# Front's q, k and v products as three half-precision products instead of one single-precision product

## What was changed

The weights are scaled by 64 and split by GpSimd once, after the constants have landed, into a float16 high part and a float16 remainder. ScalarE's copy of the transposed rows writes the high part in float16, and VectorE, in a new piece `turned_low` between `branch` and `moments`, writes the remainder from PSUM. Every float32 product becomes three float16 products (high by high, high by low, low by high) into the same PSUM tile. The scales behind it undo the 64.

```diff
+PAIR_PRODUCTS = [(h, ab) for h in range(DH) for ab in ((0, 0), (0, 1), (1, 0))]
-        u2T = m.sb("u2T", [P, DH, CHUNK])
+        u2T = m.sb("u2T", [P, 2, DH, CHUNK], F16)
+        w16 = m.sb("w16", [P, 2, DH, 3 * D], F16)
@@ gpsimd
             pool.memset(vt[:, :, :, HD:HD + 1], 1.0).then_inc(s["vt"], 1)
+            pool.wait_ge(queued["consts"], CONSTS)
+            pool.tensor_scalar(wqkv[:, :, :], wqkv[:, :, :], W_SCALE, None, ALU.mult).then_inc(s["w_scaled"], 1)
+            pool.wait_ge(s["w_scaled"], 1)
+            pool.tensor_copy(w16[:, 0], wqkv[:, :, :]).then_inc(s["w_high"], 1)
+            pool.wait_ge(s["w_high"], 1)
+            pool.tensor_tensor(w16[:, 1], wqkv[:, :, :], w16[:, 0], ALU.subtract).then_inc(s["w_low"], 1)
@@ scalar
-                    act.copy(u2T[:, h], T[h][:, :]).then_inc(s["u2T"], 1)
+                    act.copy(u2T[:, 0, h], T[h][:, :]).then_inc(s["u2T"], 1)
-                    act.activation(parts[:, 0, q], Q[q % 2][:, :], ACT.Copy, scale=QK_SCALE).then_inc(s["hi"], 1)
+                    act.activation(parts[:, 0, q], Q[q % 2][:, :], ACT.Copy, scale=QK_SCALE / W_SCALE).then_inc(s["hi"], 1)
...
@@ vector
+            def turned_low(c, b):
+                ge(dve, s["v"], 2 * c)
+                for h in range(DH):
+                    dve.wait_ge(s["u2T"], DH * c + (h + 1))
+                    dve.tensor_tensor(u2T[:, 1, h], T[h][:, :], u2T[:, 0, h], ALU.subtract).then_inc(s["u2L"], 1)
...
-                     (branch, -1), (moments, -1), (variance, -1), (taps_of(3), 0), (scale, -1), (residue(0), -2),
+                     (branch, -1), (turned_low, -2), (moments, -1), (variance, -1), (taps_of(3), 0), (scale, -1), (residue(0), -2),
@@ tensor
             def qk(q):
-                    pe.wait_ge(s["u2T"], DH * c + DH)
+                    if c == 0 and q == 0:
+                        pe.wait_ge(s["w_low"], 1)
+                    pe.wait_ge(s["u2L"], DH * c + DH)
...
-                    for h in range(DH):
-                        mm = pe.matmul(Q[q % 2][:, :], wqkv[:, h, q * P:(q + 1) * P], u2T[:, h],
-                                       start=(h == 0), stop=(h == DH - 1))
+                    for n, (h, (a, b)) in enumerate(PAIR_PRODUCTS):
+                        mm = pe.matmul(Q[q % 2][:, :], w16[:, a, h, q * P:(q + 1) * P], u2T[:, b, h],
+                                       start=(n == 0), stop=(n == len(PAIR_PRODUCTS) - 1))
...
             def values(j):
-                        for h in range(DH):
-                            mm = pe.matmul(Q[j][:, (t % 2) * D:(t % 2 + 1) * D], u2T[:, h, t * P:(t + 1) * P],
-                                           wqkv[:, h, 2 * D:3 * D], start=(h == 0), stop=(h == DH - 1))
+                        for n, (h, (a, b)) in enumerate(PAIR_PRODUCTS):
+                            mm = pe.matmul(Q[j][:, (t % 2) * D:(t % 2 + 1) * D], u2T[:, b, h, t * P:(t + 1) * P],
+                                           w16[:, a, h, 2 * D:3 * D], start=(n == 0), stop=(n == len(PAIR_PRODUCTS) - 1))
```

More of the change, by code:

```diff
@@ L153, in front_phase @@
             "ut_done gate_conv tap tanh_g tanh_c gated scan proj y ssq z stz mvz a1 sdz a2 r x1 stx mvx "
-            "a3 sdx a4 u2 tr2 u2T qk v hi low vt x1_st u2_st qk_st v_st").split()}
+            "a3 sdx a4 u2 tr2 u2T u2L w_scaled w_high w_low qk v hi low vt x1_st u2_st qk_st v_st").split()}
         x_loaded = (s["x_even"], s["x_odd"])
@@ L314, in work @@
                     act.wait_ge(s["v"], 2 * c + j + 1)
-                    act.copy(vt[:, 2 * j:2 * j + 2, :, 0:HD].rearrange("p t h d -> p (t h) d"),
-                             Q[j][:, :].rearrange("p (n d) -> p n d", d=HD)).then_inc(s["vt"], 1)
+                    act.activation(vt[:, 2 * j:2 * j + 2, :, 0:HD].rearrange("p t h d -> p (t h) d"),
+                                   Q[j][:, :].rearrange("p (n d) -> p n d", d=HD), ACT.Copy, scale=1 / W_SCALE)\
+                       .then_inc(s["vt"], 1)
                 return work
@@ L487, in work @@
                     dve.wait_ge(s["hi"], 4 * c + q + 1)
-                    dve.scalar_tensor_tensor(parts[:, 1, q], Q[q % 2][:, :], QK_SCALE, parts[:, 0, q], ALU.mult,
+                    dve.scalar_tensor_tensor(parts[:, 1, q], Q[q % 2][:, :], QK_SCALE / W_SCALE, parts[:, 0, q], ALU.mult,
                                              ALU.subtract).then_inc(s["low"], 1)
@@ L508, in turn1 @@
             def turn1(c, b):
-                ge(pe, s["u2T"], DH * (c - 4))
+                ge(pe, s["u2L"], DH * (c - 4))
                 ge(pe, s["ut_done"], DH * c)
@@ L514, in turn2 @@
             def turn2(c, b):
-                ge(pe, s["u2T"], DH * c)
+                ge(pe, s["u2L"], DH * c)
                 pe.wait_ge(s["ut_done"], DH * min(CHUNKS, c + 5))
```

## What the kernel has to compute

```python
x = x + _layernorm(_L0_attn_ref(_layernorm(x), ...))     # convolutions, decay scan, projection, norm
x = x + _layernorm(_L0_ffn_ref(_layernorm(x), ...))
# inside _L0_ffn_ref:
    qkv = x @ w_qkv                                      # 4096x256 @ 256x768
    q, k, v = jnp.split(qkv, 3, axis=-1)
    ...                                                  # causal attention, router, experts, norms
```

## The kernel as it stood

| what | value |
|---|---|
| time, median of 3 runs | 2478.77 us (2478.2 to 2481.13) |
| the profiled execution's own time, and its span | 2472.27 us, 2470.2 us |
| granted TensorE clock over the span, as a share of full speed | 0.926 |
| 120 to 150 us: busy TensorE, VectorE, ScalarE, GpSimd | 27.78, 23.70, 18.13, 0.00 us of 30 |
| 210 to 240 us: the same | 28.02, 23.22, 16.13, 0.00 us of 30 |
| granted clock in these two stretches | 1.00, 1.00 |
| one step of the pipeline, by the start of the last k product (118.53 and 150.16 us) | 31.6 us |
| one step later on, by the start of `qk(2)` (177.60 and 208.12 us) | 30.5 us |

### Its profile

One profiled execution on the slowest core, in us unless ns is written; L12 is line 12 of the kernel. 1 busy time (PEld: TensorE's weight loads), 2 busy tenths in 40 slices (PEclk: granted clock), 3 DMA queues, 4 the chain that ended last, 5 costly groups with the idle time before them and its releaser, 6 DMA issues. The chain is left out here.

```text
span 2470.2 us, 50724 instructions
## 1 busy us (share of the span) xinstructions
PE 2129.9 (86%) x19205; PEld 954.7 (39%) x19206; DVE 1865.5 (76%) x2517; ACT 1501.6 (61%) x2105; POOL 625.6 (25%) x745
## 2 busy tenths in 40 slices
PE   7999569899999999999999999999784799999910
PEld 3445312222222222222222222222342689989810
DVE  7877257888889989999999999998775345445465
ACT  5655335676777777877778877778563333333344
POOL 1000121255443334333210000000144333333222
PEclk9999867998999999999999999999896899999965
DMA  3122533424424113311310000001356311111161
GB/s 96 60 82 91 132 72 57 105 86 138 117 82 129 64 64 81 87 64 65 59 70 13 30 17 30 30 25 49 106 162 221 121 47 51 47 47 51 36 223 62
DMA packets 104032, 195.80 MB, mean 79 GB/s; under 512 B 11905, under 2 KB 71812, under 8 KB 101664
## 3 DMA queue, kind: packets, MB, share of 16 engines
q1 hardware_dynamic: 79392, 99.50, 14.9%
q0 software_dynamic: 24448, 93.65, 11.0%
HBM read 91.35 MB, written 101.44 MB: 78 GB/s over the span
## 5 line engine op out<-in xcount | busy, mean ns | idle before, releaser
L1092 ACT ACTIVATE raw<-a_R 128x1024 f32<-128x1024 f32 (+3 forms) x1152 | 1089.7, 953 | 400.1 <-PE a_R L1347 373.2
L1155 DVE TENSOR_REDUCE a_mx<-a_R 128x2 f32<-128x1024 f32 (+1 forms) x1024 | 1188.2, 1204 | 146.5 <-PE a_R L1363 61.0
L1392 PE MATMUL a_O<-raw 128*17 128x256 f32 (+4 forms) x8960 | 698.1, 384 | 26.6 <-ACT raw L1092 17.5
L1363 PE MATMUL a_R<-raw,a_Q 48*128 48x512 f16 (+3 forms) x2304 | 438.4, 377 | 86.5 <-DVE a_mx L1155 24.8
L1347 PE MATMUL a_R<-a_Q,raw 49*128 49x512 f16 (+3 forms) x2304 | 439.6, 378 | 23.1 <-DVE a_mx L1155 16.3
L996 POOL TENSOR_SCALAR_AFFINE_SELECT raw<-raw 128x256 f32<-128x256 f32 x256 | 104.0, 406 | 1033.1 <-ACT raw L1092 1031.3
L1347 PEld LDWEIGHTS a_R<-a_Q,raw 49*128 49x128 f16 x2304 | 111.6, 93 | 494.4 <-issue 243.0
L1581 ACT ACTIVATE e_g<-e_H,k_tri 128x256 f32<-128x256 f32 x312 | 130.6, 470 | 264.5 <-PE e_H L1633 264.5
L1392 PEld LDWEIGHTS a_O<-raw 128*17 128x17 f32 x8960 | 152.2, 96 | 291.9 <-issue 228.5
L1363 PEld LDWEIGHTS a_R<-raw,a_Q 48*128 48x128 f16 x2304 | 112.0, 94 | 278.0 <-ACT raw L1092 160.8
L1633 PE MATMUL e_H<-e_xT,raw 128*128 128x256 f16 x1872 | 211.7, 273 | 0.0
(11 more groups left out here) (224 smaller groups left out, 1652.9 us busy)
## 6 DMA issues: line engine op xcount, KB each, us to landing
places_d<-k_h POOLq DMA_DIRECT2D x45, 780.0 KB, 6.3
k_h<-in_w POOLq DMA_DIRECT2D x16, 1024.0 KB, 6.4
wt_d<-a_parts POOLq DMA_DIRECT2D x16, 1024.0 KB, 4.4
raw<-wt_d SPq DMA_DIRECT2D x16, 1024.0 KB, 15.2
e_x<-places_d SPq DMA_DIRECT2D x39, 260.0 KB, 2.8
qk_d<-f_parts SPq DMA_DIRECT2D x8, 1024.0 KB, 4.5
a_Q<-qk_d SPq DMA_DIRECT2D x48, 128.0 KB, 5.0
raw<-qk_d SPq DMA_DIRECT2D x48, 128.0 KB, 9.3
```

What stands on the lines that cost most here:

```text
L1092: act.activation(Pt[:, n % P_SLOTS, :, c0:], R[:, 2 * slot:2 * slot + 2, c0:], ACT.Exp, scale=HD ** -0.5 / (QK_SCALE * QK_SCALE)).then_inc ...
L1155: dve.tensor_reduce(row.rearrange("p (b a t) -> p b a t", b=2, a=2)[:, :, pr, t], R[:, 2 * slot:2 * slot + 2, 0:width], AX.X, ALU.max).the ...
L1363: mm = pe.matmul(R[:, 2 * slot + b, at:at + width], queries(q)[rows, pair, t * P:(t + 1) * P], Kt[rows, pair, kk * CHUNK:kk * CHUNK + widt ...
L1392: mm = pe.matmul(O[h * VW:h * VW + HD + 1, cols], V[:, kk * TPC + j, g * GROUP + h, :], Pt[:, (2 * step + h // 2) % P_SLOTS, h % 2, cols], ...
```

## Measured

Slower: a run takes 0.53% more time than it did.

The changed kernel takes 2491.99 us (median of 6 runs, 2488.01 to 2494.36), the kernel before 2479.14 us beside it (6 runs, 2474.1 to 2481.13). The ratio is 1.0053, with an interval of 1.0040 to 1.0066: 12.9 us slower. This lies outside the predicted range.

A forecast was written before the change was run, and what follows sets the result against it. Front was taken as bound by a ring of TensorE, VectorE and ScalarE, turning most of TensorE's gain into waiting. Early steps 0.2 us longer and later ones 0.4 us shorter were summed to about 2 us less: 2477 us, range 2468 to 2484.

The forecast's parts named there:

- The split was to be harmless: In front: GpSimd's split of the weights should be done long before the first q product; no cost was given.
- The remainders were to make the gate product some 1 us later: In front's steps: two VectorE remainders ahead of the moments insert 1.4 us, less about 0.4 us from a shorter v product.
- the shorter products to give 0.8 us back: In front's steps: q, k and v products behind the delayed gate product regain about 0.8 us before the ring closes.
- early steps grow by 0.2 us: In front: early steps about 0.2 us longer; later ones, without `scale0` and its rows, about 0.4 us shorter.
- The ring of waits: In front: TensorE, VectorE and ScalarE wait on each other; TensorE stands still 2.22 us every step until ScalarE empties a gate tile.
- The saving of up to 28 us on TensorE: In front: float16 q, k and v products take up to 28 us less TensorE time, 3.5 us a chunk, mostly becoming waiting.
- The way to the other side: In front: TensorE gets nothing back in the ring, all eight steps grow by 1 us, 2487 us; slower had chance 0.15.
- two that cancel: In front's last two steps: the added remainder and the shorter products cancel.
- 2460: Whole kernel: the time it would be near, in us, if TensorE's saving set the time.

The follow-up runs named there:

- the last two kernels: The changed kernel with weights split by ScalarE and VectorE: without the rows' remainders, 2466.39 us; with them and two idle products a full step, 2473.36 us.

## Review

### Why the prediction was wrong

The prediction was 2477 us, within 0.2% of the kernel before; the change costs 12.9 us (2491.99 against 2479.14 us). The main cause is two costs that the sum did not hold, both in front, which ends 16.45 us later. GpSimd's split of the weights holds up VectorE while the pipeline fills: 9.6 us at front's end. And TensorE's clock falls to its lower level in each of the five full steps (those with q and k products in which TensorE waits for the gate's tanh): two idle products in that wait, which kept the clock up, took 9.4 us back. Taken by the parts of the change, one added after the other, the end of front went from 293.19 us before to 288.24 us with the shorter products alone (weights split by ScalarE and VectorE), 300.04 us with the remainders of the transposed rows and 309.64 us with GpSimd's split: 5.0 us won, 11.8 and 9.6 us lost. The cost of the clock lies within these parts and does not come on top.

**The split was to be harmless, since it is done long before the first q product. This step failed.** It is indeed done by 25.9 us, and the first q product starts at 85.3 us. But the step asked only whether its result comes in time, not what else it delays. While GpSimd's three passes ran, four small VectorE instructions took 8.6 us instead of 1.1, and all that followed moved by 7.6 us; TensorE's longer wait behind them, at the lower clock, added some 2 us. With the three passes added alone to the kernel before, the time rose by 8.5 us; with the split moved to ScalarE and VectorE in the changed kernel, the loss shrank from 12.9 to 3.3 us. The Trainium skill's page "SBUF — State Buffer", section "Who interferes with whom", says that VectorE and GpSimd share one pair of ports as an exclusive lock: a VectorE instruction with two SBUF inputs contends with a GpSimd instruction that reads SBUF, and one in a two-port mode contends with GpSimd, where whichever comes first holds the pair for its whole instruction. The trace agrees in three of the four: a 0.27 us instruction took 1.08 us, one of 0.41 us took 1.63, one of 0.28 us took 3.08, each ending within 0.3 us of the end of a GpSimd pass. The first (0.16 us became 2.85) ended 0.9 us before the pass beside it did. That the passes are the cause is shown by adding and moving them; that the ports are the way is argued from these ends.

**The remainders were to make the gate product some 1 us later, and the shorter products to give 0.8 us back, so early steps grow by 0.2 us. The ring of waits was right, but a term was missing: the clock.** With the remainders alone on the kernel before, the full steps at the upper clock took 32.6 and 31.4 us instead of 31.6 and 30.5, which is the 1 us. But the shorter products bring TensorE to its wait earlier: in the early steps it grew from 2.22 us to 3.71 us in the changed kernel (3.41 us with the shorter products alone, 2.36 us with the remainders alone). After it the granted clock fell to its lower level: from the gate product behind the wait the next work came 2.8 us late (0.9 in the first gate product, 1.3 in the six k products, 0.65 in the next gate products), and the step took 34.2 us instead of 31.6. With two idle products in that wait the clock stayed up, the steps took 31.4 us, 0.2 us less than before, and front ended 9.4 us earlier. So the ring without the clock was forecast within 0.6 us a step (the early steps took 31.4 us where 31.8 were forecast, the later ones 29.5 where 30.1 were). The Trainium skill's page "TensorE: Matmul & The Clock Gate", section "HAM oscillation — how this bites in real kernels", describes such a case: a wait that returns in each turn of a loop makes the clock fall in each turn. The trace agrees in the changed kernel, where the clock fell in all five full steps; in the kernel before it fell in one of five, with waits of 1.98 to 2.22 us. The one fall of before, behind the wait of 2.22 us that ended at 149.23 us, cost 1.7 us and was in the trace when the prediction was made.

**The saving of up to 28 us on TensorE was over-sized.** It compared busy sums, and the one of before holds stretches at the lower clock. At the upper clock a q or k product went from 1.72 to 1.29 us and half the v products of a chunk from 1.73 to 1.31 us: 32 times 0.43 and 16 times 0.42, about 20 us. That most of it would turn into waiting was right; what the waiting does was not asked.

**The way to the other side** was named as every step growing by 1 us, 2487 us. The time went that way and beyond, for another reason: the first two full steps grew by 2.7 and 2.6 us, the last two not at all (30.5 us before and after), and 9.7 us came in the first two steps, before the first changed product.

Three smaller readings do not come out either. The wait of 2.22 us "in every step" is 2.09 us in the first full step and 1.98 us in the last two. Three early steps longer by 0.2 us, three later ones shorter by 0.4 us and two that cancel make about 0.6 us less and not 2. And 28 us off the kernel before would be near 2451, not 2460. None of them decides the outcome.

What stays open is how the loss in front shows in the medians: the kernel before varied between 2470.8 and 2482.9 us in the runs beside the last two kernels, and what follows front took between 2174.8 and 2179.9 us in the eight profiled executions, so a difference in front is not found to the microsecond in the medians (8.5 against 9.3 us for the split alone, 7.5 against 12.3 for the remainders alone, of which 1.6 us came before the first remainder). It also stays open why the clock was low for longer in the drain (the stretch behind the last gate tanh) when both costs were repaired (2473.36 us, 3.9 us below the kernel before, with an interval that reaches no change).

### What to carry to other kernels

A pass put on an idle engine need not be free: three GpSimd passes took 7.6 us of VectorE's time here. Look at what the busy engines do in that stretch, and look for instructions that get longer, as no wait was shown. When TensorE is the busiest engine but stands in a ring with others, shortening its work lengthens its wait, and its clock can fall behind that wait (here in all five full steps, where it fell in one before, and in two of them the wait had not grown); compare the granted clock of the stretch, not only the busy time. A few products that nobody reads, put into the wait, tell the clock from the ring in one run.

### What the runs showed of the hardware

Work that nothing needs made the changed kernel faster: two float32 products a step, 1.7 us of TensorE, took 9.4 us off front's end. The length of the wait alone did not tell whether the clock falls. After waits of 1.98 us it fell in two of six cases between single-precision products (the kernel before, the split alone, the remainders alone) and in all six between half-precision ones (the changed kernel, the split moved, the shorter products alone). After waits of 3.33 to 3.71 us between half-precision products it fell in all nine; with the idle products, which left waits of 1.84 to 2.00 us in the early full steps, in one of six.
